# Gate and up product in high and low fp32r parts, with the split of rows and weights on ScalarE and VectorE

## The chip, the cores and the metric

The kernel runs on one core of a Trainium2 chip. The metric is device time in microseconds (us) of one execution. Engines are named as in the profile: PE is TensorE (PEld its weight loads), ACT is ScalarE, DVE is VectorE, POOL is GpSimd, SP is SyncE, which issues the plain DMAs.

## The reference, cut to what matters

Two blocks: an int8 SmoothQuant gated MLP on four sequences of 512 tokens, and a mixture of 32 experts on the 2048 resulting tokens. The change touches the second one alone. Per expert it computes

```
gu = x @ w_gu.T                      # 512 -> 2*192, float32
g, u = split(gu, 2); h = silu(g) * u # 192
acc = acc + h @ w_d.T * ce[:, None]  # 192 -> 512, ce is 0 where the expert wasn't chosen
```

## The kernel before, in words

The first 318 us (the SmoothQuant block, the router, and a table that sorts the chosen tokens by expert) stay as they are. Then comes the expert stage. Its work is cut into tiles of at most 128 token rows of one expert; here there are 68 tiles for 32 experts, and nearly every expert has two of them, one per half of the tokens. Each engine runs a loop of its own over the tiles, in an order written out by hand, two tiles to a trip; semaphores tie the loops together.

For tile i:

- POOL `gather` (L541) fetches the rows by indirect DMA into `got`, three tiles ahead. PE `rows_across` (L919) transposes them into PSUM `pT`, ACT `rows_across` (L699) copies them to `gT`, which lies in the memory of `f_grid`.
- PE `gate_up` (L931) multiplies `gT` with the expert's `wgu`, four chunks of 128, in float32, into `pH`. The profile shows each float32 product as two weight loads and two matmuls, 8 per tile.
- ACT `silu_gate` (L718) and DVE `inner` (L1322, L1323) make the inner rows `hh`; PE `inner_across` (L937, L939) transposes them into `pA`.
- ACT `inner_across` (L714) rounds them to `hT_high` in fp32r, DVE `inner_low` (L1328) subtracts to get `hT_low`. PE `down` (L947 to L953) makes the product out of five fp32r matmuls of 512 columns: high rows by high and low weights, low rows by high weights.
- DVE `row_weights` (L1315, L1307) picks the rows' weights and the index of a later gather. ACT `weigh_rows` writes the target index (`tok_out`, L724), for which it waits until the add of two tiles ago has landed, and the weighted rows (L726). POOL `add_rows` (L554) adds them to the output by an indirect DMA.

Once per expert ACT `high_parts` (L709) rounds the down weights and DVE `low_parts` (L1338, L1340) subtracts. Both look the expert up first: a `value_load` reads `begin_i`, and an `If` skips the work when no expert begins. The weights of four experts lie in a ring that SP refills (L364 to L367) when the last tile of an expert is through.

PE's order in the loop is: transposes of the rows of tile i+1, transposes of the inner rows of i-1, gate and up of i, down of i-1.

Of the kernel before, what the change touches and what calls it, by code (L numbers as in the profile page):

```python
# [27 lines left out]
P = 128  # L28
# [24 lines left out]
def build(nc, x, w1, w2, g_x, g_f, gate_w, gate_up_t, down_t, out):  # L53
# [17 lines left out]
    assert B % 2 == 0 and TILES % 2 == 0 and TILES <= 2 * P and E <= 32 and 2 * FREST == P  # L71
# [3 lines left out]
    with ExitStack() as ctx:  # L75
# [17 lines left out]
        front.prod = sb("f_prod", [P, TT, D])  # L93
# [23 lines left out]
        sg = sb("sg", [P, TT, I])  # L117
        x2n = sb("x2n", [P, TT, D])
# [77 lines left out]
        wgu = sb("wgu", [P, RING, DC, GU])  # L196
# [14 lines left out]
        gT = [carve(DC * P).rearrange("p (c t) -> p c t", c=DC) for q in range(2)]  # L211
# [5 lines left out]
        with ExitStack() as entries_only:  # L217
            x_in = entries_only.enter_context(nc.sbuf_tensor("x_in", [P, B, TT, D], F32))
# [3 lines left out]
        hT_high, hT_low = ([sb(f"hT_{part}{q}", [P, 2, P], F32R) for q in range(2)] for part in ("high", "low"))  # L222
        d_high = sb("d_high", [P, RING, 2, D], F32R)
# [78 lines left out]
        gT_ready = sem("gT_ready")  # L302
        gu_ready = sem("gu_ready")
# [6 lines left out]
        dup_ready = sem("dup_ready")  # L310
        high_ready = sem("high_ready")
# [268 lines left out]
        def _(act_e):  # L580
# [116 lines left out]
            def rows_across(i, q):  # L697
                act_e.wait_ge(gT_filled, i + 1)
                nc.scalar.activation(gT[q], pT[q][:].rearrange("p (c t) -> p c t", c=DC), ACT.Copy).then_inc(gT_ready, 1)  # L699
# [4 lines left out]
            def high_parts(e):  # L704
# [24 lines left out]
            high_parts(0)  # L729
            begin = begins(1)  # L730
# [4 lines left out]
            silu_gate(0, 0)  # L735
            with act_e.Fori(0, trips) as it:
                for i, q in ((2 * it + 1, 1), (2 * it + 2, 0)):
                    inner_across(i - 1, 1 - q)
                    rows_across(i + 1, 1 - q)

                    begin = begins(i + 1)
                    with act_e.If(begin != 0):
                        high_parts(begin - 1)
                    silu_gate(i, q)
                    act_e.wait_ge(wt_ready, i)
# [3 lines left out]
        def _(pe):  # L749
# [172 lines left out]
            def expert_slot(i):  # L922

                e = nc.tensor.value_load(eid_i[0:1, bass.ds(i, 1)], min_val=0, max_val=E - 1)
                return e, nc.tensor.snap(e % RING, min_val=0, max_val=RING - 1)

            def gate_up(i, q, e, slot):
# [466 lines left out]
```

## Time and profile before

| | before |
|---|---|
| median of 3 runs | 666.1 us (661.81 to 666.47) |
| the profiled execution | 666.63 us, of it the span 664.7 us |
| first transposes of inner rows to the last (L937) | 332.6 to 646.7 us, 68 tiles |
| PE busy in the middle of the expert stage | 20.0 of 20 us |
| DVE / ACT / POOL busy there | 9.4 / 10.0 / 13.2 of 20 us |
| granted TensorE clock there | 1.00 |
| DMA share there | 0.95 |

The profiled execution lies at the upper end of the three runs, 0.5 us above their median. Busy shares are of one stretch; a PE that is busy all the time may still be waiting in the small, since the ends of its matmuls are modelled.

### The profile page before, as it was taken

The numbers are of one execution on the slowest core, as the hardware profiler recorded it, in microseconds if no ns is written. First come the engines' busy times: TensorE is split into PE (matmuls) and PEld (weight loads), VectorE is DVE, ScalarE is ACT, GpSimd is POOL, SyncE is SP. The second block draws the span as 40 slices with busy tenths as digits, with TensorE's granted clock in tenths as the row PEclk, the third lists the DMA queues.
The fourth block names the chain that finished last, engine by engine and source line by source line (L and its number), as shares of the span: only waits on it lengthen the run. The fifth ranks groups of instructions, "written<-read, shape, count | busy, mean of one in ns | idle before, by whom it ended". The sixth has DMA issues, their size and how long they took to land.

```text
span 664.7 us, 11848 instructions
## 1 busy us (share of the span) xinstructions
PE 503.2 (76%) x2302; PEld 356.6 (54%) x2311; DVE 341.2 (51%) x966; ACT 305.7 (46%) x596; POOL 294.3 (44%) x261
## 2 busy tenths in 40 slices
PE   2466586767847647135499899999999999899991
PEld 1344545644735526034266467666666666566671
DVE  3548777587486571899233244344433433334430
ACT  2072690565284343046244355545555444445550
POOL 4502463234226220300244556666665664555663
PEclk9659698659578755569599999999999999999997
DMA  7077221033004003000137889999999988789743
GB/s 224 33 266 209 95 86 44 0 107 117 0 0 162 1 8 124 4 0 0 49 73 189 204 219 242 233 238 252 262 244 238 240 209 226 172 204 233 164 56 41
DMA packets 54942, 90.85 MB, mean 137 GB/s; under 512 B 9787, under 2 KB 28219, under 8 KB 54928
## 3 DMA queue, kind: packets, MB, share of 16 engines
q0 software_dynamic: 15792, 33.72, 26.3%
q1 hardware_dynamic: 39136, 56.97, 25.6%
q8 instruction: 6, 0.10, 0.1%
q14 instruction: 8, 0.07, 0.0%
HBM read 68.63 MB, written 27.02 MB: 144 GB/s over the span
## 4 chain that ended last, share of the span: by engine, by line
PE 47%; DVE 14%; issue 12%; DMA 10%; ACT 7%; POOL 5%; POOLq 1%; DVEq 1%; SPq 1%; ACTq 0%
PE pH L931 20%; DMA out_rows<-f_grid,tok_out 7%; PE pT L919 4%; DVE am L1026 3%; PE pT L800 2%; POOL f_grid L464 2%; PE pB L947 2%; PE pB L950 2%; PE pB L952 2%; PE pB L953 2%; PE pB L948 2%; ACT f_grid L612 2%; PE pA L768 2%; PE pB L831 2%; ACT f_qT L628 2%
## 5 line engine op out<-in xcount | busy, mean ns | idle before, releaser
L931 PE MATMUL pH<-wgu,f_grid 128*128 x552 | 194.2, 495 | 0.2
L554 POOL DMA_INDIRECT out_rows<-f_grid,tok_out x68 | 115.2, 1694 | 46.0 <-ACT f_grid L726 21.5
L931 PEld LDWEIGHTS pH<-wgu,f_grid 128*128 128x128 f32 x552 | 100.5, 192 | 59.5 <-issue 5.1
L541 POOL DMA_INDIRECT got<-rows,tok_now x71 | 75.0, 1057 | 97.9 <-PE pT L919 68.4
L1328 DVE TENSOR_TENSOR hT_low<-pA,hT_high 128x256 fp32r<-128x256 f32 x68 | 28.9, 425 | 98.3 <-ACT hT_high L714 93.8
L1322 DVE TENSOR_TENSOR f_grid<-f_grid,pH 128x192 f32<-128x192 f32 x69 | 24.5, 354 | 74.5 <-issue 42.0
L726 ACT ACTIVATE f_grid<-pB,wt 128x512 f32<-128x512 f32 x68 | 46.7, 687 | 20.5 <-PE pB L953 20.4
L919 PE MATMUL pT<-ident,got 128*128 128x128 f32 x284 | 44.0, 278 | 13.6 <-DMA got<-rows,tok_now 10.5
L718 ACT ACTIVATE f_grid<-pH 128x192 f32<-128x192 f32 x69 | 22.6, 327 | 60.6 <-issue 43.6
L919 PEld LDWEIGHTS pT<-ident,got 128*128 128x128 f32 x284 | 35.2, 143 | 26.5 <-DMA got<-rows,tok_now 11.8
L947 PE MATMUL pB<-d_high,hT_high 128*128 x68 | 45.3, 666 | 3.6 <-issue 3.5
L724 ACT ACTIVATE tok_out<-tok_i 128x1 int32 x68 | 13.7, 202 | 69.1 <-DMA out_rows<-f_grid,tok_out 57.2
L699 ACT ACTIVATE f_grid<-pT 128x512 f32<-128x512 f32 x70 | 41.9, 599 | 6.3 <-PE pT L919 6.3
L477 POOL TENSOR_TENSOR b_prod<-b_prod,x_in 128x512 f32<-128x512 f32 x16 | 19.8, 1271 | 46.3 <-DVE b_prod L1077 46.3
L709 ACT ACTIVATE d_high<-wd (+1 forms) x32 | 33.9, 1058 | 13.5 <-issue 7.3
L1338 DVE TENSOR_TENSOR d_low<-wd,d_high (+1 forms) x32 | 22.2, 693 | 28.8 <-issue 27.9
L464 POOL TENSOR_TENSOR f_grid<-w_in,f_s_row 128x512 f32<-128x512 f32 x16 | 19.8, 1274 | 27.7 <-ACT f_s_row L605 27.7
L693 ACT ACTIVATE f_qT<-f_qT,label 128x1024 f16<-128x1024 f16 x16 | 18.4, 1150 | 29.1 <-DVE f_qT L1267 28.7
L905 PE MATMUL pB<-f_grid,f_qT 128*128 128x192 f16 x128 | 16.2, 273 | 20.3 <-ACT f_qT L693 20.3
L714 ACT ACTIVATE hT_high<-pA 128x256 fp32r<-128x256 f32 x68 | 25.6, 377 | 4.3 <-PE pA L939 4.1
L800 PE MATMUL pT<-ident,f_grid 128*128 128x128 f32 x128 | 23.0, 328 | 5.7 <-ACT f_qT L628 5.5
L952 PE MATMUL pB<-d_high,hT_low 128*128 x68 | 26.9, 396 | 0.0
(212 smaller groups left out, 999.8 us busy)
## 6 DMA issues: line engine op xcount, KB each, us to landing
wgu<-in_L_ffn_gate_up_proj SPq DMA_DIRECT2D x128, 192.0 KB
wd<-in_L_ffn_down_proj SPq DMA_DIRECT2D x32, 256.0 KB
w_in<-in_fside_BxS2xS SPq DMA_DIRECT2D x4, 1024.0 KB, 5.7
wd<-in_L_ffn_down_proj SPq DMA_DIRECT2D x32, 128.0 KB
out_rows<-b_prod SPq DMA_DIRECT2D x4, 1024.0 KB, 4.6
rows<-x2n SPq DMA_DIRECT2D x4, 1024.0 KB, 4.2
x_in<-in_x SPq DMA_DIRECT2D x3, 1024.0 KB, 8.4
w_in<-in_ctx SPq DMA_DIRECT2D x4, 512.0 KB, 3.4
```

The source lines that it names most:

```text
L464: pool.tensor_tensor(v.grid[:, 1, t, :], v.w_in[:, t, :], v.s_row[:], ALU.mult).then_inc(v.w_scaled, 1)
L541: pool.indirect_dma_start(out=got[q][:], out_offset=None, in_=rows, in_offset=bass.IndirectOffsetOnAxis(ap=tok_now[q][:, 0:1], axis=0), bo ...
L554: pool.indirect_dma_start(out=out, out_offset=bass.IndirectOffsetOnAxis(ap=tok_out[q][:, 0:1], axis=0), in_=yy[q], in_offset=None, compute ...
L699: nc.scalar.activation(gT[q], pT[q][:].rearrange("p (c t) -> p c t", c=DC), ACT.Copy).then_inc(gT_ready, 1)
L709: nc.scalar.activation(d_high[:, bass.ds(e % RING, 1)], wd[:, bass.ds(e % RING, 1)], ACT.Copy).then_inc(high_ready, 1)
L726: nc.scalar.activation(yy[q], pB[q][:], ACT.Copy, scale=wt[:, bass.ds(i, 1)]).then_inc(y_ready, 1)
L800: mm = nc.tensor.transpose(v.stage[k % 2][:, t * P:(t + 1) * P], v.grid[:, g, t, c * P:(c + 1) * P], ident[:])
L919: mm = nc.tensor.transpose(pT[q][:, c * P:(c + 1) * P], got[q][:, c * P:(c + 1) * P], ident[:])
L931: mm = nc.tensor.matmul(pH[q][:, 0:GU], gT[q][:, c, :], wgu[:, bass.ds(slot, 1), c, :], start=(c == 0), stop=(c == DC - 1))
L947: nc.tensor.matmul(dst, hT_high[q][:, 0, :], d_high[:, bass.ds(slot, 1), 0, :], start=True, stop=False)
L952: nc.tensor.matmul(dst, hT_low[q][:, 0, :], d_high[:, bass.ds(slot, 1), 0, :], start=False, stop=False)
L1328: nc.vector.tensor_tensor(hT_low[q][:], pA[q][:, 0:2 * P].rearrange("p (c t) -> p c t", c=2), hT_high[q][:].bitcast(F32), ALU.subtract).th ...
```

## The change

Gate and up are multiplied as the down product already is. ACT copies the transposed rows to `gT_high` in fp32r, DVE subtracts them from PSUM to `gT_low` (`rows_low`, new). Once per expert ACT rounds the 1536 columns of the gate-up weights to `gu_high` (two buffers), and DVE writes the difference in place over the raw weights (`gu_low`, printed as `gu_raw_then_low`). PE then makes 12 fp32r matmuls of 384 columns in place of 4 float32 products. The gate-up weights are split two tiles ahead, the down weights one tile ahead, and both splits stand behind `silu_gate` and `inner` in their loops, each behind a `value_load` and an `If` of its own. Some tensors of the first block share memory with new ones.

```diff
+            def gate_up_high(e):
                 act_e.wait_ge(weights_ready, e + 1)
                 act_e.sem_inc(passed, 1)
+                nc.scalar.activation(gu_high[:, bass.ds(e % 2, 1)], wgu[:, bass.ds(e % RING, 1)], ACT.Copy).then_inc(gu_high_ready, 1)
+
+            def down_high(e):
                 nc.scalar.activation(d_high[:, bass.ds(e % RING, 1)], wd[:, bass.ds(e % RING, 1)], ACT.Copy).then_inc(high_ready, 1)
+            def high_parts(i):
+                begin = begins(i + 1)
+                with act_e.If(begin != 0):
+                    gate_up_high(begin - 1)
+                begin = begins(i)
+                with act_e.If(begin != 0):
+                    down_high(begin - 1)
...
                     inner_across(i - 1, 1 - q)
                     rows_across(i + 1, 1 - q)
-                    begin = begins(i + 1)
-                    with act_e.If(begin != 0):
-                        high_parts(begin - 1)
                     silu_gate(i, q)
+                    high_parts(i + 1)
                     act_e.wait_ge(wt_ready, i)
                     weigh_rows(i - 1, 1 - q)
...
-            def gate_up(i, q, e, slot):
-                pe.wait_ge(weights_ready, e + 1)
+            def gate_up(i, q, e, slot, side):
+                pe.wait_ge(gu_low_ready, e + 1)
                 pe.wait_ge(gT_ready, i + 1)
+                dst = pH[q][:, 0:GU]
                 for c in range(DC):
-                    mm = nc.tensor.matmul(pH[q][:, 0:GU], gT[q][:, c, :], wgu[:, bass.ds(slot, 1), c, :],
-                                          start=(c == 0), stop=(c == DC - 1))
+                    nc.tensor.matmul(dst, gT_high[q][:, c, :], gu_high[:, bass.ds(side, 1), c, :], start=(c == 0), stop=False)
+                    nc.tensor.matmul(dst, gT_high[q][:, c, :], gu_low[:, bass.ds(slot, 1), c, :], start=False, stop=False)
+                pe.wait_ge(gT_low_ready, i + 1)
+                for c in range(DC):
+                    mm = nc.tensor.matmul(dst, gT_low[q][:, c, :], gu_high[:, bass.ds(side, 1), c, :],
+                                          start=False, stop=(c == DC - 1))
...
+            def rows_low(i, q):
+                dve.wait_ge(gT_ready, i + 1)
+                nc.vector.tensor_tensor(gT_low[q][:], pT[q][:].rearrange("p (c t) -> p c t", c=DC), gT_high[q][:].bitcast(F32),
+                                        ALU.subtract).then_inc(gT_low_ready, 1)
+
+            def gate_up_low(e, number):
+                dve.wait_ge(gu_high_ready, number)
+                dve.sem_inc(passed, 1)
+                nc.vector.tensor_tensor(gu_low[:, bass.ds(e % RING, 1)], wgu[:, bass.ds(e % RING, 1)],
+                                        gu_high[:, bass.ds(e % 2, 1)].bitcast(F32), ALU.subtract).then_inc(gu_low_ready, 1)
...
                     row_weights(i + 1, 1 - q)
                     inner_low(i - 1, 1 - q)
-                    begin = begins(i)
-                    with dve.If(begin != 0):
-                        low_parts(begin - 1, begin)
+                    rows_low(i + 1, 1 - q)
                     inner(i, q)
+                    low_parts(i + 1)
```

On DVE, this is one tile's part of the loop before, from the pick of the row weights (L1315) to the inner rows (L1322, L1323). A lookup shows as TENSOR_LOAD of `begin_i` with its branch.

```order
L1315 SCALAR_TENSOR_TENSOR pick,wt<-iota_e,eid_f,got 128x32
L1307 COPY tok_now<-f_wscale 128x1
L1328 TENSOR_TENSOR hT_low<-pA,hT_high 128x256
L1332 TENSOR_LOAD begin_i
L1356 COMPARE_AND_BRANCH
L1338 TENSOR_TENSOR d_low<-wd,d_high 128x512
L1340 TENSOR_TENSOR d_high<-wd,d_high 64x512
L1356 UNCONDITIONAL_BRANCH
L1322 TENSOR_TENSOR f_grid<-f_grid,pH 128x192
L1323 TENSOR_TENSOR f_grid<-f_grid,pH 128x64
```

The same part of DVE's loop after the change (line numbers are those of the changed kernel):

```order
L1336 SCALAR_TENSOR_TENSOR pick,wt<-iota_e,eid_f,got 128x32
L1349 TENSOR_TENSOR hT_low<-pA,hT_high 128x256
L1358 TENSOR_TENSOR gT_low<-pT,gT_high 128x512
L1343 TENSOR_TENSOR f_grid<-f_grid,pH 128x192
L1344 TENSOR_TENSOR f_grid<-f_grid,pH 128x64
L1353 TENSOR_LOAD begin_i
L1380 COMPARE_AND_BRANCH
L1365 TENSOR_TENSOR gu_raw_then_low<-gu_raw_then_low,gu_high 128x1536
L1383 COMPARE_AND_BRANCH
L1372 TENSOR_TENSOR d_low<-wd,d_high 128x512
L1374 TENSOR_TENSOR d_high<-wd,d_high 64x512
```

The weights' low parts moved from ahead of the inner rows to behind them; a subtraction for every tile (L1358) now stands ahead of the inner rows, and there are two branches, with a lookup ahead of each, where there was one.

On ACT, one tile's part of the loop before, from the rounding of the inner rows (L714) to the weighted rows (L726):

```order
L714 ACTIVATE hT_high<-pA 128x256
L699 ACTIVATE f_grid<-pT 128x512
L702 TENSOR_LOAD begin_i
L742 COMPARE_AND_BRANCH
L709 ACTIVATE d_high<-wd 128x1024
L718 ACTIVATE f_grid<-pH 128x192
L724 ACTIVATE tok_out<-tok_i 128x1
L726 ACTIVATE f_grid<-pB,wt 128x512
```

And after the change:

```order
L734 ACTIVATE hT_high<-pA 128x256
L707 ACTIVATE gT_high<-pT 128x512
L738 ACTIVATE f_grid<-pH 128x192
L710 TENSOR_LOAD begin_i
L725 COMPARE_AND_BRANCH
L717 ACTIVATE gu_high<-gu_raw_then_low 128x1536
L728 COMPARE_AND_BRANCH
L720 ACTIVATE d_high<-wd 128x1024
L744 ACTIVATE tok_out<-tok_i 128x1
L746 ACTIVATE f_grid<-pB,wt 128x512
```

The silu (L738) now comes right behind the copy of the rows, and the weights' high parts stand between it and the target index of the add.

## Rows read from the trace of the kernel before

**Rows 1.** The page: granted TensorE clock in 40 slices of the span
```profile
PEclk9659698659578755569599999999999999999997
```

**Rows 2.** PE's timeline: start, length; the first L919; the 5th, 12th, 49th, 55th L937
```profile
323.91 1.11 PE L919 MATMUL pT<-ident,got 128*128 128x128 f32 x4 [9.79 <-DMA got<-rows,tok_now]
...
350.56 0.27 PE L937 MATMUL pA<-ident,f_grid 128*128 128x128 f32 x1
...
388.62 0.27 PE L937 MATMUL pA<-ident,f_grid 128*128 128x128 f32 x1
...
554.08 0.27 PE L937 MATMUL pA<-ident,f_grid 128*128 128x128 f32 x1
...
587.38 0.27 PE L937 MATMUL pA<-ident,f_grid 128*128 128x128 f32 x1
```

**Rows 3.** PE's timeline through one tile with nothing late
```profile
337.61 2.75 PE L931 MATMUL pH<-wgu,f_grid 128*128 x8
...
339.89 0.69 PE L947 MATMUL pB<-d_high,hT_high 128*128 x1
...
340.42 0.40 PE L948 MATMUL pB<-d_low,hT_high 128*128 x1
...
341.34 0.60 PE L919 MATMUL pT<-ident,got 128*128 128x128 f32 x4
```

**Rows 4.** PE's weight loads of the router's logits, float32, 32 columns moving, clock 0.50
```profile
259.24 2.90 PEld L831 LDWEIGHTS pB<-gwT,x2nT 128*128 128x128 f32 x13
```

**Rows 5.** Timeline round a late PE: inner rows, transposes, gate-up, its silu
```profile
513.18 0.35 DVE L1322 TENSOR_TENSOR f_grid<-f_grid,pH 128x192 f32<-128x192 f32 x1 [2.24 <-ACT f_grid L718]
...
513.59 0.33 PE L937 MATMUL pA<-ident,f_grid 128*128 128x128 f32 x1 [0.18 <-DVE f_grid L1322]
...
514.06 2.84 PE L931 MATMUL pH<-wgu,f_grid 128*128 x8
...
516.94 0.33 ACT L718 ACTIVATE f_grid<-pH 128x192 f32<-128x192 f32 x1 [1.98 <-issue]
```

**Rows 6.** Groups of DVE and ACT by line: xcount, busy us, mean ns, idle before
```profile
L1328 DVE TENSOR_TENSOR hT_low<-pA,hT_high 128x256 fp32r<-128x256 f32 x68 | 28.9, 425 | 98.3 <-ACT hT_high L714 93.8 <-issue 4.6
L1338 DVE TENSOR_TENSOR d_low<-wd,d_high x31 | 21.5, 693 | 27.9 <-issue 27.9
...
L1340 DVE TENSOR_TENSOR d_high<-wd,d_high x31 | 21.2, 685 | 1.0
...
L1055 DVE TENSOR_TENSOR b_grid<-b_grid,pH 128x1024 f32<-128x1024 f32 x4 | 4.9, 1222 | 8.0 <-ACT b_s_row L605 8.0
...
L709 ACT ACTIVATE d_high<-wd x31 | 32.8, 1059 | 8.0 <-issue 7.3
```

**Rows 7.** DVE's timeline behind a wait: with a taken If, and with a skipped one
```profile
579.57 0.42 DVE L1328 TENSOR_TENSOR hT_low<-pA,hT_high 128x256 fp32r<-128x256 f32 x1 [4.67 <-ACT hT_high L714]
...
580.78 0.69 DVE L1338 TENSOR_TENSOR d_low<-wd,d_high  x1 [0.78 <-issue]
...
547.18 0.42 DVE L1328 TENSOR_TENSOR hT_low<-pA,hT_high 128x256 fp32r<-128x256 f32 x1 [1.92 <-ACT hT_high L714]
...
548.67 0.35 DVE L1322 TENSOR_TENSOR f_grid<-f_grid,pH 128x192 f32<-128x192 f32 x1 [1.06 <-ACT f_grid L718]
```

**Rows 8.** Timeline of the output's adds: target indices on ACT, issues on POOL
```profile
474.12 0.20 ACT L724 ACTIVATE tok_out<-tok_i 128x1 int32 x1 [1.90 <-DMA out_rows<-f_grid,tok_out]
...
475.75 1.59 POOL L554 DMA_INDIRECT out_rows<-f_grid,tok_out  x1 [0.33 <-issue]
...
482.65 0.20 ACT L724 ACTIVATE tok_out<-tok_i 128x1 int32 x1 [1.53 <-DMA out_rows<-f_grid,tok_out]
...
507.23 0.69 DVE L1340 TENSOR_TENSOR d_high<-wd,d_high  x1
...
507.35 2.04 POOL L554 DMA_INDIRECT out_rows<-f_grid,tok_out  x1 [0.87 <-issue]
...
572.93 1.59 POOL L554 DMA_INDIRECT out_rows<-f_grid,tok_out  x1 [0.56 <-issue]
```

More of the change, by code:

```diff
@@ L70, in build @@
     RING = 4
[L71 removed]
+    assert TT == DC and B % 2 == 0 and TILES % 2 == 0 and TILES <= 2 * P and E <= 32 and 2 * FREST == P
     rows = nc.dram_tensor("rows", [N + P, ROW], F32, kind="Internal").ap()
@@ L217, in build, with for_entries @@
         with ExitStack() as entries_only:
-            x_in = entries_only.enter_context(nc.sbuf_tensor("x_in", [P, B, TT, D], F32))
+            def for_entries(name, shape):
+                return entries_only.enter_context(nc.sbuf_tensor(name, shape, F32))
+            x_in = for_entries("x_in", [P, B, TT, D])
+            x2n = for_entries("x2n", [P, TT, D])
+            front.prod = for_entries("f_prod", [P, TT, D])
+            sg = for_entries("sg", [P, TT, I])
         hT_high, hT_low = ([sb(f"hT_{part}{q}", [P, 2, P], F32R) for q in range(2)] for part in ("high", "low"))
+        gT_high, gT_low = ([sb(f"gT_{part}{q}", [P, DC, P], F32R) for q in range(2)] for part in ("high", "low"))
+        gu_high = sb("gu_high", [P, 2, DC, GU], F32R)
         d_high = sb("d_high", [P, RING, 2, D], F32R)
@@ L728, in _ @@
             trips = nc.scalar.value_load(trips_i[0:1, 0:1], min_val=1, max_val=TILES // 2)
-            high_parts(0)
-            begin = begins(1)
+            gate_up_high(0)
             rows_across(0, 0)
             rows_across(1, 1)
-            with act_e.If(begin != 0):
-                high_parts(begin - 1)
+            down_high(0)
             silu_gate(0, 0)
+            high_parts(1)
             with act_e.Fori(0, trips) as it:
@@ L939, in inner_across, with down @@
                 nc.tensor.transpose(pA[q][:, P:2 * P], hh[q][:, P:2 * P], ident[:]).then_inc(hT_filled, 1)
-            def down(i, q, e, slot):
+            def down(i, q, e, slot, side):
                 pe.wait_ge(low_ready, 2 * e + 2)
@@ L1341, in low_parts @@
                                         d_high[0:FREST, bass.ds(e % RING, 1), 1, :].bitcast(F32), ALU.subtract).then_inc(low_ready, 1)
+            def low_parts(i):
+                begin = begins(i + 1)
+                with dve.If(begin != 0):
+                    gate_up_low(begin - 1, begin)
+                begin = begins(i)
+                with dve.If(begin != 0):
+                    down_low(begin - 1, begin)
             trips = nc.vector.value_load(trips_i[0:1, 0:1], min_val=1, max_val=TILES // 2)
@@ L1345, in _ @@
             next_index(1, 1)
-            low_parts(0, 1)
+            gate_up_low(0, 1)
             row_weights(0, 0)
+            rows_low(0, 0)
             row_weights(1, 1)
+            rows_low(1, 1)
+            down_low(0, 1)
             inner(0, 0)
+            low_parts(1)
             with dve.Fori(0, trips) as it:
```

19 lines of the change are left out of this document (8 added, 11 removed).

## The prediction

> **What bounds the kernel now.** I read the page first, then PE's timeline, then who waits for whom in the expert stage. The change touches nothing ahead of that stage, so all of it is decided between 319 and 650 us. The clock row [rows 1] stands at 9 (0.9 and over) for nearly all of this stage: PE runs at the 2.4 GHz level there, and products can be priced at that level. Next I took the start of the inner transposes (L937) of every tile as the beat of the loop. Between the 12th and the 49th they take (554.08 - 388.62)/37 = 4.47 us a tile; from the first (332.6 us) to the 5th 4.48; from the 55th to the last (646.7 us) 4.57 [rows 2]. Together that is 242.7 us for 54 tiles, 4.495 each, **8.99 us for a pair** of tiles, which is one expert. The 13 tiles in between, 5th to 12th and 49th to 55th, take 38.1 and 33.3 us: there the adds to the output queue up one behind the other. I let these 13 stand as they are, since faster products don't shorten an add.
>
> In a tile with nothing late PE goes without a gap: gate and up 2.28 us to the start of the down product, down 1.45 us to the transposes [rows 3], and some 0.65 us of transposes, together 4.39. So PE is the first bound. A second one is almost as near. The odd tiles' add goes from one target index on ACT over POOL and the DMA to the next: 474.12 to 475.75 to 482.65 us, 1.63 + 6.90 = **8.53 us for a pair** [rows 8]; ACT is idle 1.5 to 1.9 us ahead of each of these, the rows say for the DMA. Whatever PE gains, a pair can't come under about 8.5.
>
> **The change, part by part.**
>
> *PE.* Before, the eight float32 halves start (2.28 - 0.03)/7 = 0.32 us apart. The fp32r products of 512 columns stand (341.34 - 340.42)/4 = 0.23 us apart [rows 3], 0.213 of it the columns at 2.4 GHz. For 384 columns that is 0.160 + 0.02 = 0.18. Could the weight load be the longer part? 13 float32 loads with only 32 columns behind them take 2.90 us at clock 0.50 [rows 4], 0.22 each, so 0.11 at full clock: no. New: 12 x 0.18 = 2.16 us against 8 x 0.32 = 2.57. PE gains 0.41 us a tile and its own beat would be 3.97, 7.94 a pair. From the first gate-up start to its silu I take 2.88 us [rows 5] less the 0.41 and the shorter last product (0.16 in place of 0.32; some 0.12 of it shows), 2.35.
>
> [...]
>
> *ACT.* The row copy only changes its type. New is 1536 columns of high parts per expert: 1024 columns take 1.059 us [rows 6]; at the same slope as from 512 (about 0.6), 1536 take 1.48. That is 0.74 us a tile on an engine half idle; its busy time doesn't matter, its place does.
>
> *DVE.* New is `rows_low`, 512 columns out of PSUM: between 0.425 for 256 and 1.222 for 1024 [rows 6], so 0.70, and 0.74 with its gap. Once per expert come 1536 columns of low parts: 512 take 0.693 and the slope is 1.04 ns a column, so 1.76.
>
> *The lookups.* A lookup with a taken `If` behind a wait costs time in which DVE does nothing: from the start of L1328 to L1338 there are 1.21 us, 0.78 of them idle and put down to issue [rows 7]; that is about the shortest of the 31. With a skipped `If` the trace has only an upper bound, 1.49 us from L1328 to L1322 [rows 7], and there the silu was what came last. Before, this lookup stood behind `inner_low`, ahead of the silu's own result, under PE's gate-up. Now both engines look up right behind the silu and the inner rows, twice. ACT has just waited for PE there, so its sequencer can't have run ahead; I take 1.2 us to the first taken one.
>
> *The loop that results.* In an even tile the next expert's gate-up weights are split. Start at its silu and follow who waits:
>
> - silu to `gu_high` 1.2, `gu_high` 1.48, handover 0.05
> - `gate_up_low` on DVE 1.76 + 0.04
> - queued behind it on DVE: row weights 0.36, `inner_low` 0.42 + 0.04, `rows_low` 0.74
> - then the inner rows of the odd tile, which PE waits for: 513.18 to 513.59 = 0.41; transposes to gate-up 0.47 [rows 5]
> - gate and up 2.35 to the next even silu
>
> Sum 9.32 us for a pair. Without DVE's queue PE would be at 7.94 and the inner rows would be wanted some 1.3 us earlier; so the gain of 0.8 is used up and 0.3 more is lost. PE's down product of the even tile waits in the same queue, for `inner_low`, and ends at about the same time.
>
> The odd tile has a loop of the same kind over the down weights: silu to `d_high` 1.2 plus a skipped lookup, 1.06, 0.05, the two subtractions 1.44, then the same 0.36, 0.46, 0.74, 0.41, 0.47, 2.35. With the skipped one at nothing that is 8.54, with 1.03 (1.49 less the 0.46 of `inner_low`) 9.57. I take the middle, 9.06, under the even loop; the upper end goes into the range.
>
> *The rest.* The first product is no later: its weights are split by 319 + 1.5 + 1.8 = 322 us, while the first gathered rows are transposed at 323.9 [rows 2]. The slice from 316 to 332 us has a 5 in the clock row [rows 1]; at half the clock 12 x 0.36 against 8 x 0.64 saves 0.8. The last three tiles begin no expert and run at PE's beat: 3 x 0.42 = 1.3 saved. SP, POOL and the bytes moved are as before.
>
> *Sum*, against the profiled execution of 666.6 us, which is 0.5 over the median: 27 pairs x (9.32 - 8.99) = +8.9, less 2.1, gives 673.4. I say **673 us**, 1% slower.
>
> **The rivals.**
>
> *The relief arrives.* If the sequencers run ahead through the lookups, the chain from the silu to `gu_high` is only the silu's 0.33 us and the even loop 8.45; the odd one falls below it. Then the add of the odd tiles binds at 8.53: 27 x (-0.46) - 2.1 = -14.5, 652 us. For it: in this trace ACT often goes from the target index through to L709 without a gap, with a lookup between. Against it: all 31 lookups on DVE show idle time of the issue kind, 27.9 us in all [rows 6], and the new ones stand behind a wait that is really waited for. Half of the effect (0.6 us) gives 8.9 or so, 662 us. If the adds didn't bind either, PE's 7.94 would give 666.6 - 28.4 - 2.1 = 636; the idle time ahead of both target indices speaks against that [rows 8].
>
> *Both loops are longer.* Skipped lookup at its bound and 1.5 us for the taken one: even loop 9.62, odd loop 9.87. That is 27 x 0.88 - 2.1 = +21.7, 688 us. It decides from the point where silu to `d_high` is over 1.9 us.
>
> *The subtraction on DVE against POOL's issues.* While L1340 ran, an add's issue took 2.04 us in place of 1.59, and L1340 its normal 0.69 [rows 8, 6]. The 1.76 us of `gate_up_low` meet the gather's issue, at most 0.5 us longer, and POOL has time for it while 9.3 binds: no cost. The mechanism as a full lock instead: whichever is second stands still; the gather starts shortly ahead of the subtraction, which then begins 0.8 us later in the even loop, 10.1 us, 27 x 1.13 - 2.1 = +28, 695 us. This is what the Trainium skill states in "SBUF — State Buffer", section "SBUF: two separate sides": the shared port pair is an exclusive lock and the loser fully blocks. By that rule one of the two had to stand still at 507 us; the trace shows one slowed by 0.45 and the other not at all.
>
> *The change doesn't do what it says.* That fp32r at 384 columns runs at the float32 rate would need 0.21 us or more a product; the row of 512 columns at 0.23 leaves no room for it.
>
> **How the numbers follow.** Even loop as summed, 9.1 to 9.6 (667 to 681 us): 0.5. Lookups partly or fully hidden, 650 to 667 us: 0.33, and of this 0.25 lies under 659. Longer loops, 681 to 690: 0.12. The lock or something not seen, over 690 or under 650: 0.05. The range of 8 in 10 goes from 652 (the add's bound) to 686. The three runs spread by 0.7%, so under 1% there is no telling from no change. Faster by over 1% (under 659.4): 0.25. Within 1%: 0.33, since the likeliest case begins inside it. Slower by over 1% (over 672.8): 0.42.
>
> **What would show it.** In the changed profile: the 12 products start 0.18 us apart. DVE's idle time ahead of the inner rows (74.5 us for L1322 before) nearly vanishes, while PE waits for them ahead of the inner transposes in odd tiles. A gap of some 0.8 us put down to issue stands between the silu and `gu_high`. ACT no longer waits for the DMA ahead of the target index in undisturbed pairs. A pair takes 9.1 to 9.6 us, and the 13 queued tiles some 71 us as before. Wrong is the forecast if ACT goes from the silu to `gu_high` without a gap: then the add's wait stays and pairs are 8.5. Wrong in the other direction it is if `d_high` comes over 2 us behind its silu.

## The result and the profile after

The changed kernel takes 717.1 us (median of 10 runs, 700.5 to 722.6), the kernel before 661.7 in the same session (10 runs, 654.2 to 666.5). The ratio is 1.0689, 95% interval 1.0600 to 1.0778: 7% slower. (The ratio compares undisturbed runs alone, the medians take all runs.) Forecast were 673 us and at most 686, so the sign was that of the likeliest case and the size was far off.

The profiled execution took 705.4 us, its span 703.4. Its page, part 1 and two rows of part 2, beside [rows 1]:

```profile
PE 481.5 (68%) x2578; PEld 394.5 (56%) x2587; DVE 435.6 (62%) x1068; ACT 348.7 (50%) x628; POOL 299.5 (43%) x261
...
PE   3375669487486451638878878797787887878881
...
PEclk9588895698686555888989899999999999999996
```

The clock is still at 8 or 9 in the expert stage (granted clock 0.96 between 340 and 640 us, 1.00 before), while PE's busy time in that stretch falls from 289.4 to 239.5 of 300 us: the stage is slower because PE now stands idle. The starts of the inner transposes (here L958) give the stage from first to last as 322.5 to 684.7, 362.2 us, against 314.1 before [rows 2]. The median pair of tiles takes **10.66 us against 8.92**. By the sum of the prediction, the 27 pairs with nothing queued take 10.65 us each on average against 8.99, which is 44.8 of the 48.1 us; the 13 queued tiles take the other 3.3. (That the span grew by only 38.7 comes from the stage's start, which lies between 322 and 333 us in the profiled executions of this study, for either kernel.)

PE's timeline of a tile with nothing late, to hold against [rows 3]:

```profile
500.18 0.27 PE L958 MATMUL pA<-ident,f_grid 128*128 128x128 f32 x1
...
500.75 0.34 PE L948 MATMUL pH<-gu_high,gT_high 128*128 x1
500.93 0.34 PE L949 MATMUL pH<-gu_raw_then_low,gT_high 128*128 x1
...
501.81 0.87 PE L952 MATMUL pH<-gu_high,gT_low 128*128 x4
502.52 0.40 PE L968 MATMUL pB<-d_high,hT_high 128*128 x1
...
504.11 0.27 PE L958 MATMUL pA<-ident,f_grid 128*128 128x128 f32 x1
```

The products start 0.18 us apart and the tile takes 504.11 - 500.18 = 3.93 us (0.18 and 3.97 were forecast). Such is every second tile. The next one takes 510.51 - 504.11 = 6.40. Here it is, with a whole pair around it, on all four engines:

```profile
507.46 0.15 DVE L1328 COPY tok_now<-f_wscale 128x1 int32 x1
507.58 0.50 PE L968 MATMUL pB<-d_high,hT_high 128*128 x1 [0.98 <-DVE d_high L1374]
508.62 1.05 POOL L549 DMA_INDIRECT got<-rows,tok_now  x1 [2.94 <-DMA out_rows<-f_grid,tok_out]
509.61 0.67 ACT L746 ACTIVATE f_grid<-pB,wt 128x512 f32<-128x512 f32 x1
509.97 1.59 POOL L562 DMA_INDIRECT out_rows<-f_grid,tok_out  x1 [0.30 <-issue]
510.02 0.65 PE L935 MATMUL pT<-ident,got 128*128 128x128 f32 x4 [1.02 <-issue]
510.51 0.27 PE L958 MATMUL pA<-ident,f_grid 128*128 128x128 f32 x1
511.92 0.15 DVE L1328 COPY tok_now<-f_wscale 128x1 int32 x1
513.04 0.33 ACT L738 ACTIVATE f_grid<-pH 128x192 f32<-128x192 f32 x1 [1.24 <-PE pH L952]
513.07 1.05 POOL L549 DMA_INDIRECT got<-rows,tok_now  x1 [1.50 <-DVE tok_now L1328]
514.43 1.59 POOL L562 DMA_INDIRECT out_rows<-f_grid,tok_out  x1 [0.31 <-issue]
514.80 1.06 ACT L720 ACTIVATE d_high<-wd  x1 [1.43 <-issue]
516.30 0.69 DVE L1372 TENSOR_TENSOR d_low<-wd,d_high  x1 [2.40 <-issue]
517.74 0.25 DVE L1336 SCALAR_TENSOR_TENSOR pick<-iota_e,eid_f,got 128x32 f32<-128x32 f32 x1
517.98 0.42 DVE L1349 TENSOR_TENSOR hT_low<-pA,hT_high 128x256 fp32r<-128x256 f32 x1
518.45 0.50 PE L973 MATMUL pB<-d_high,hT_low 128*128 x1 [0.37 <-DVE hT_low L1349]
520.49 0.65 PE L935 MATMUL pT<-ident,got 128*128 128x128 f32 x4 [1.30 <-issue]
520.98 0.27 PE L958 MATMUL pA<-ident,f_grid 128*128 128x128 f32 x1
```

Two things are to be seen. First the chain of the pair, 510.51 to 520.98: silu at 513.04, `d_high` 514.80, `d_low` 516.30, `inner_low` ends 518.40, and then **2.09 us to the row transposes (L935)**, whose idle time is put down to issue. Between the down product and L935 stands the top of PE's loop with its two expert lookups, for which its sequencer has no time until the last wait of the down product is over. (Of the 2.09 us, 0.46 are the last two products of the down product: so far apart stand L973 and L935 in the tile without the top of the loop.) Second POOL: the gather (L549) goes out 1.00 us after the end of the index copy (L1328), 512.07 to 513.07, and the add (L562) stands queued behind it, though ACT had its rows ready at 509.61 + 0.67 = 510.28. The add goes out 4.15 us late. At 508.62 the row names the DMA, but in the kernel the gather waits for no add, and the distance from the copy's end, 507.61, is again 1.01: here too it was the index. Of the 54 gathers between 340 and 640 us, 38 go out 0.97 to 1.04 us after the end of an index copy (12 of 64 before). From the weighted rows' end to the add's issue it takes 3.87 us on average there, 2.07 before.

PE's waits of the same stretch, by line:

```profile
L935 PE MATMUL pT<-ident,got 128*128 128x128 f32 x219 | 35.7, 287 | 30.5 <-issue 27.8 <-DMA got<-rows,tok_now 2.7
L958 PE MATMUL pA<-ident,f_grid 128*128 128x128 f32 x54 | 15.2, 281 | 0.0
```

### The profile page after: what moved, and what is told of

Read it like the earlier page. It is cut to its first block, busy times and chain, and to the rows that moved or that the text cites. A ratio compares the mean times of both kernels' runs of the same rounds, so it can differ in the third digit from the quotient of the medians.

```text
span 703.4 us, 13658 instructions
## 1 busy us (share of the span) xinstructions
PE 481.5 (68%) x2578; PEld 394.5 (56%) x2587; DVE 435.6 (62%) x1068; ACT 348.7 (50%) x628; POOL 299.5 (43%) x261
## 4 chain that ended last, share of the span: by engine, by line
PE 26%; issue 19%; DVE 16%; DMA 13%; ACT 10%; POOL 7%; DVEq 4%; ACTq 3%; POOLq 1%; SPq 0%
DMA out_rows<-f_grid,tok_out 11%; PE pH L948 3%; PE pH L949 3%; PE pH L952 3%; PE pT L935 2%; DVE am L1047 2%; ACT gu_high L717 2%; DVEq L1353 2%; POOL f_grid L472 2%; ACTq L710 2%; PE pT L816 2%; ACT f_qT L636 2%; ACT f_grid L620 2%; PE pB L847 1%; DMA got<-rows,tok_now 1%
## 5 line engine op out<-in xcount | busy, mean ns | idle before, releaser
L562 POOL DMA_INDIRECT out_rows<-f_grid,tok_out x68 | 120.6, 1773 | 41.8 <-ACT f_grid L746 21.2
L549 POOL DMA_INDIRECT got<-rows,tok_now x71 | 74.4, 1048 | 143.8 <-DMA out_rows<-f_grid,tok_out 72.6
L948 PE MATMUL pH<-gu_high,gT_high 128*128 x276 | 103.2, 374 | 0.1
L949 PE MATMUL pH<-gu_raw_then_low,gT_high 128*128 x276 | 97.7, 354 | 0.0
L1365 DVE TENSOR_TENSOR gu_raw_then_low<-gu_raw_then_low,gu_high (+1 forms) x32 | 56.4, 1762 | 38.8 <-ACT gu_high L717 35.9
L935 PE MATMUL pT<-ident,got 128*128 128x128 f32 x284 | 46.7, 289 | 46.6 <-issue 33.9
L935 PEld LDWEIGHTS pT<-ident,got 128*128 128x128 f32 x284 | 34.0, 145 | 66.8 <-issue 47.7
L952 PE MATMUL pH<-gu_high,gT_low 128*128 x276 | 61.2, 344 | 0.0
L948 PEld LDWEIGHTS pH<-gu_high,gT_high 128*128 128x128 f32 x276 | 55.1, 200 | 0.7 <-issue 0.7
L949 PEld LDWEIGHTS pH<-gu_raw_then_low,gT_high 128*128 128x128 f32 x276 | 55.3, 201 | 0.0
L717 ACT ACTIVATE gu_high<-gu_raw_then_low (+1 forms) x32 | 47.8, 1493 | 14.8 <-issue 7.6
L952 PEld LDWEIGHTS pH<-gu_high,gT_low 128*128 128x128 f32 x276 | 51.4, 196 | 0.0
L1358 DVE TENSOR_TENSOR gT_low<-pT,gT_high 128x512 fp32r<-128x512 f32 x70 | 48.0, 686 | 3.8 <-ACT gT_high L707 2.2
L707 ACT ACTIVATE gT_high<-pT 128x512 fp32r<-128x512 f32 x70 | 41.8, 597 | 5.8 <-PE pT L935 5.8
L738 ACT ACTIVATE f_grid<-pH 128x192 f32<-128x192 f32 x69 | 23.2, 336 | 43.1 <-PE pH L952 39.0
```

Of the source, the lines that this page charges most:

```text
L549: pool.indirect_dma_start(out=got[q][:], out_offset=None, in_=rows, in_offset=bass.IndirectOffsetOnAxis(ap=tok_now[q][:, 0:1], axis=0), bo ...
L562: pool.indirect_dma_start(out=out, out_offset=bass.IndirectOffsetOnAxis(ap=tok_out[q][:, 0:1], axis=0), in_=yy[q], in_offset=None, compute ...
L707: nc.scalar.activation(gT_high[q][:], pT[q][:].rearrange("p (c t) -> p c t", c=DC), ACT.Copy).then_inc(gT_ready, 1)
L717: nc.scalar.activation(gu_high[:, bass.ds(e % 2, 1)], wgu[:, bass.ds(e % RING, 1)], ACT.Copy).then_inc(gu_high_ready, 1)
L935: mm = nc.tensor.transpose(pT[q][:, c * P:(c + 1) * P], got[q][:, c * P:(c + 1) * P], ident[:])
L948: nc.tensor.matmul(dst, gT_high[q][:, c, :], gu_high[:, bass.ds(side, 1), c, :], start=(c == 0), stop=False)
```

## The experiments

Every ratio is to the kernel before, run in the same session. Each change in ratio below is against 1.0689; 0.01 is 6.6 us. Some of the ratios that are compared come from different sessions, and their intervals reach about 0.01 to either side. "Pair" is the median pair of tiles in the profiled execution (8.92 before, 10.66 after).

**First round: lookups and order.** My theory after the first look was the lookups: PE's two, and two each on ACT and DVE behind the silu and the inner rows.

`pe_lookups_ahead`: PE looks nothing up at the top of the loop. Both expert numbers are looked up in the pass before, ahead of its second down product, and carried in registers:

```diff
-                first, second = expert_slot(i - 1), expert_slot(i)
+                first = slots(nc.tensor.snap(next_first, min_val=0, max_val=E - 1))
+                second = slots(nc.tensor.snap(next_second, min_val=0, max_val=E - 1))
...
-                third = expert_slot(i + 1)
+                e_third = expert_at(i + 1)
+                third = slots(e_third)
+                nc.tensor.reg_mov(next_first, e_third)
+                nc.tensor.reg_mov(next_second, expert_at(i + 2))
```

> The changed kernel with one difference on PE: the expert numbers of the next trip are looked up ahead of the second down product and kept in two registers, so that none is looked up at the top of the loop. Theory 1 (PE's two lookups at the loop's top are exposed, because the odd tile's down product now waits for its low rows: 2.07 us from that wait's end to the row transposes): a pair of tiles falls from 10.4 to between 9.0 and 9.4 us, the time from 717 to 675 to 690 us, and the transposes stand under 0.9 us behind that wait's end. Rival (DVE's queue, as my prediction summed it, holds PE up at the inner transposes in any case): under 5 us gained, PE waits elsewhere.

Measured: 700.0 us, ratio 1.0504 (1.0417 to 1.0591), pair 10.04. PE's idle time ahead of L935 between 340 and 640 us falls from 30.5 to 4.7 us:

```profile
L935 PE MATMUL pT<-ident,got 128*128 128x128 f32 x224 | 35.9, 285 | 4.7 <-DMA got<-rows,tok_now 3.9 <-issue 0.8
```

So the lookups at the top of the loop did hold PE, and taking them away was worth 0.6 us a pair. The theory's 675 to 690 us and its pair of 9.0 to 9.4 were missed: what is late next stands close behind.

`loads_ahead`, ACT's and DVE's two lookups of a tile ahead of silu and inner rows instead of behind:

```diff
+                    far, near = begins(i + 2), begins(i + 1)
                     silu_gate(i, q)
-                    high_parts(i + 1)
+                    high_parts(far, near)
```

> The changed kernel with both begin numbers loaded ahead of the wait of the silu (ACT) and of the inner rows (DVE); only the branches stay behind. If the two lookups behind the odd silu cost 1.4 us of idle ACT as the profile has it: silu to the down weights' high parts falls from 1.76 to about 0.9 us, a pair by 0.7 to 0.9, the time to 690 to 697 us. If it is PE's own sequencer alone that binds, or the split weights' busy time: within 5 us of 717.

Measured: 691.2 us, 1.0372 (1.0285 to 1.0459), pair 10.18. The time is as expected. `d_high` now stands 0.40 us behind its silu, less than the 0.9 expected, and still the pair fell by 0.48 only, not by 0.7 to 0.9.

`down_split_back`, the down parts split where the kernel before does it, ahead of silu and inner rows, gate-up parts behind:

```diff
+                    down_part(begins(i + 1))
                     silu_gate(i, q)
-                    high_parts(i + 1)
+                    gate_up_part(begins(i + 2))
```

> The changed kernel with the split of the down weights back where it stood: ahead of the silu on ACT, ahead of the inner rows on DVE, each with its own lookup there; the gate-up weights' split stays behind. If the order on ACT (silu, two lookups, high parts 1.06, then target index, weighted rows and rounding of the inner rows) is what makes the odd down product late: it starts without a wait, PE runs ahead again and hides its own lookups too, and the time falls to 665 to 685 us. If the amount of work on DVE (0.74 a tile and 1.76 an expert more) binds: over 700 us.

Measured: 698.0 us, 1.0473 (1.0393 to 1.0553), pair 10.38. It lies between the two answers, 665 to 685 and over 700.

`order_and_lookups`, all three at once, with PE's edit as above:

```diff
+                    far, near = begins(i + 2), begins(i + 1)
+                    down_part(near)
                     silu_gate(i, q)
-                    high_parts(i + 1)
+                    gate_up_part(far)
```

> The three together: down split back ahead of silu and inner rows, begin numbers loaded ahead of the waits, PE's expert numbers a trip ahead. If waits and lookups are the whole loss, the loop comes down to the add of the odd tiles (8.53 us a pair in the trace of before) or PE's 7.9: 645 to 660 us, under the kernel before. If the added work itself binds (DVE), it stays at 670 or over.

Measured: 710.4 us, 1.0659 (1.0577 to 1.0741), pair 10.78: next to nothing gained, where 645 to 660 us were expected. Its timeline shows one reason:

```profile
479.55 0.69 DVE L1369 TENSOR_TENSOR gT_low<-pT,gT_high 128x512 fp32r<-128x512 f32 x1
480.75 0.33 ACT L737 ACTIVATE f_grid<-pH 128x192 f32<-128x192 f32 x1 [1.23 <-PE pH L955]
482.05 0.69 DVE L1383 TENSOR_TENSOR d_low<-wd,d_high  x1 [1.81 <-issue]
...
483.49 0.35 DVE L1354 TENSOR_TENSOR f_grid<-f_grid,pH 128x192 f32<-128x192 f32 x1
...
483.90 0.33 PE L961 MATMUL pA<-ident,f_grid 128*128 128x128 f32 x1 [1.60 <-DVE f_grid L1354]
```

With its two lookups DVE is 1.81 us without work, now ahead of the inner rows: the silu was ready at 481.08, the rows begin at 483.49, and PE waits 1.60. In this pair the two lookups and the down parts, all ahead of the inner rows, make PE wait.

**Second round: one lookup a tile and engine, carried in registers.** `carried` keeps the order of the change:

```diff
-                begin = begins(i + 1)
+                begin = nc.scalar.snap(far, min_val=0, max_val=E)
                 with act_e.If(begin != 0):
                     gate_up_high(begin - 1)
...
+            def next_begin(i):
+                nc.scalar.reg_mov(near, nc.scalar.snap(far, min_val=0, max_val=E))
+                nc.scalar.reg_mov(far, begins(i))
```

> The changed kernel in its own order, with one lookup a tile on each of PE, ACT and DVE in place of three a pair (PE) and two a tile (ACT, DVE): the numbers are carried over in registers, and the next is looked up behind the long operations. If a lookup costs its engine's sequencer about 1 us wherever it stands behind a wait, and the loss is mostly lookups: high parts of the down weights stand under 0.9 us behind the silu, no gap of 2 us ahead of PE's row transposes, a pair under 9.2 us, time 665 to 680 us. If the place of the splits or the work itself is the loss: 690 us or more.

Measured: 689.0 us, 1.0428 (1.0316 to 1.0540), pair 9.95. The 665 to 680 us and the pair under 9.2 were missed. `carried_down_back` also puts the down parts ahead of silu and inner rows:

```diff
+                    down_part()
                     silu_gate(i, q)
                     gate_up_part()
-                    down_part()
                     next_begin(i + 3)
```

> As carried, with the split of the down weights ahead of the silu on ACT and ahead of the inner rows on DVE as in the kernel before. If lookups and place are two separate losses: 10 to 20 us under carried, 650 to 665 us, near the kernel before or under it. If only the lookups counted: equal to carried within 5 us. If DVE's row (subtractions ahead of the inner rows) binds now: over carried.

Measured: 683.2 us, 1.0363 (1.0235 to 1.0491), pair 9.53; expected were 650 to 665, and the gain over `carried` lies within the intervals. `rows_low_behind` is that with `rows_low` behind the inner rows on DVE:

```diff
-                    rows_low(i + 1, 1 - q)
                     down_part(0)
                     inner(i, q)
+                    rows_low(i + 1, 1 - q)
```

> As carried_down_back, with the low parts of the rows (0.69 us a tile) behind the inner rows on DVE in place of ahead of them. If DVE's queue ahead of the inner rows holds PE's inner transposes: faster than carried_down_back by 5 to 15 us. If the low rows are then late for the last four gate-up products: equal or slower.

Measured: 688.6 us, 1.0427 (1.0311 to 1.0543); no gain. `weights_not_split` is the changed kernel without the two long split instructions, ACT's and DVE's. It multiplies by expert 0's high part and by the raw weights, so its values are not the reference's:

```diff
                 with dve.If(begin != 0):
-                    gate_up_low(begin - 1, begin)
+                    dve.wait_ge(gu_high_ready, begin)
+                    dve.sem_inc(gu_low_ready, 1)
```

> The changed kernel, but the gate-up weights of all experts but the first are not split (the semaphores are only raised; the products use expert 0's high parts and the raw weights as low parts, so the values aren't the reference's). Order, lookups, row split, down split and the 12 fp32r products stay. ACT does 1.48 us and DVE 1.76 us less per expert. If the splits' work were the loss, a pair would fall by about 1.5 us or more, to 665 to 675 us. If order and lookups are the loss, the odd tile's chain stays and the time is 695 us or more.

Measured: 697.8 us, 1.0530 (1.0410 to 1.0650), pair 10.50. The splits themselves are about 0.016 of the 0.069 (the intervals overlap). Lookups (0.026) and splits together leave more than a third open; the theory "the lookups are it" had fallen. `carried_down_back` shows what is left, POOL and the adds:

```profile
ACT tok_out L751 <- DMA out_rows<-f_grid,tok_out: 68.8, 43, 4.3
POOL got L549 <- DMA out_rows<-f_grid,tok_out: 48.5, 13, 4.2
POOL got L549 <- DVE tok_now L1347: 34.6, 12, 5.0
```

(Waits between 340 and 640 us: total, times, longest.) As said above, the gather's code has no wait for the adds, which the second line names; 29 of the 60 gathers go out 1.0 us after an index copy. The gather's two lines in the kernel before:

```profile
POOL got L541 <- DVE tok_now L1307: 3.9, 2, 2.2
POOL got L541 <- DMA out_rows<-f_grid,tok_out: 2.9, 1, 2.9
```

There the copy ended at 482.15 us, 0.2 ahead of PE's transposes, for which the gather waits as well (the pair at 482 us). In the changed kernel the copy is written by `row_weights` at the top of the next tile, behind the 1.76 us of `gate_up_low` or the 1.44 of `down_low`.

**Third round: the index.** `index_ahead` is `carried_down_back` and moves `row_weights`, and the index that it writes, ahead of the long subtraction:

```diff
                 for i, q in ((2 * it + 1, 1), (2 * it + 2, 0)):
-                    row_weights(i + 1, 1 - q)
...
                     inner(i, q)
+                    row_weights(i + 2, q)
                     gate_up_part()
```

> As carried_down_back, and VectorE does the next tile's row weights, and with them the index of the gather behind it, ahead of the low parts of the gate-up weights instead of behind them. Theory (with the lookups out, GpSimd's gather is issued late since its index stands behind a 1.76 us instruction on VectorE, and the add behind it is late too): 672 to 678 us against 683. Rival (the gather is not waited for, and the row weights now delay the weights' low parts by 0.4 us): 683 to 690 us.

Measured: 661.9 us (4 runs), beside 665.2 for the kernel before on that chip; better than the 672 to 678 of the theory. Repeated with more runs:

> index_ahead once more, with more rounds: lookups carried in registers, the down product's parts ahead of silu and the inner rows, row weights and index ahead of the gate-up low parts. Expected as in its first 4 runs, 0.98 to 1.005 times the kernel before, 652 to 668 us.

Measured: 661.5 us, **0.9922 (0.9861 to 0.9983)**, pair 8.74. One move took 0.044, more than any other, and the version is 0.8% faster than the kernel before. `index_alone` is the same move in the changed kernel, all else as it is:

> The changed kernel with one edit: VectorE does the row weights and the gather's index for tile i+2 behind tile i's inner rows and ahead of the weights' low parts; lookups and the order of the splits stay. Theory A (the gather's late index is a cause by itself): 690 to 700 us, some 20 us less than 717. Theory B (the lookups hold the loop anyway, since VectorE's own two lookups and TensorE's two stay; the index is hidden until they go): 708 to 717 us. If it comes to 665 us, the index was all of it and the lookups nothing.

Measured: 692.5 us, 1.0445 (1.0358 to 1.0533), pair 10.13: a cause by itself. Its timeline of POOL, and its waits between 340 and 640 us with those of the changed kernel under them:

```profile
500.90 1.05 POOL L549 DMA_INDIRECT got<-rows,tok_now  x1 [1.01 <-PE pT L935]
502.52 1.78 POOL L562 DMA_INDIRECT out_rows<-f_grid,tok_out  x1 [0.57 <-issue]
```

```profile
POOL got L549 <- PE pT L935: 69.8, 41, 2.7
...
ACT tok_out L744 <- DMA out_rows<-f_grid,tok_out: 5.0, 4, 1.4
```

```profile
POOL got L549 <- DMA out_rows<-f_grid,tok_out: 66.9, 20, 4.5
...
ACT tok_out L744 <- DMA out_rows<-f_grid,tok_out: 35.2, 23, 3.3
...
POOL got L549 <- DVE tok_now L1328: 21.1, 13, 2.2
```

The gather waits for PE again, as before the change, and ACT's wait for the adds ahead of the output's index falls from 35.2 to 5.0 us. ACT does `hT_high`, which the down product needs, behind that wait. From the weighted rows' end to the add's issue it takes 2.24 us on average in place of 3.87.

The move also takes 0.25 us of row weights off DVE's path. `row_weights_alone` (on `index_alone`) and `back_row_weights_alone` (on `index_ahead`) keep that and leave the index late:

```diff
                                                accum_out=wt[:, bass.ds(i, 1)]).then_inc(wt_ready, 1)
-                next_index(i + 2, q)
...
+                    next_index(i + 3, 1 - q)
                     inner_low(i - 1, 1 - q)
```

> As index_alone, but only the row weights stand ahead of the weights' low parts; the gather's index is written where the changed kernel writes it, behind the low parts. Theory (the late index holds GpSimd, whose adds stand behind the gather): 707 to 718 us, as the changed kernel. Rival (the row weights on VectorE's own path were what cost): 690 to 697 us, as index_alone.

> As index_ahead, but only the row weights stand ahead of the gate-up low parts; the gather's index is written behind them, as in carried_down_back. Theory (late index): 678 to 686 us. Rival (the row weights on VectorE's path): 658 to 667 us.

Measured: 712.4 us, 1.0712 (1.0535 to 1.0889), and 679.6 us, 1.0296 (1.0191 to 1.0401). Both are where they were without the move, the second clear of `index_ahead`'s 0.9922, the first only just clear of `index_alone` (up to 1.0533). **A copy of one element per partition, 0.15 us, set late, is the difference.** The adds follow the index as well: from weighted rows to the add's issue it takes 3.72 and 3.02 us with the late index, as in the changed kernel (3.87) and `carried_down_back` (3.11), and 2.24 and 2.46 with the early one.

**The prices again, and the kernel before.** `back_not_split` leaves the gate-up splits out of `carried_down_back`, `index_no_split` out of `index_ahead`, both with the edit of `weights_not_split` and its wrong values:

> As carried_down_back, but without the splits of the gate-up weights behind expert 0's: TensorE multiplies by expert 0's high part and by the raw weights where their low part should stand, so the gate-up values are wrong from the second expert on, and the instructions, waits and loads are otherwise the same. Theory (with the lookups out, the split instructions are what is left of the loss, 1.49 us of ScalarE and 1.76 us of VectorE for each of some 56 tiles): 650 to 665 us. Rival (what is left is order, the add's round trip and the transfers): 675 us or more.

> As index_ahead, but without the splits of the gate-up weights behind expert 0's (expert 0's high part and the raw weights are multiplied, so gate-up values are wrong from the second expert on). Theory (with lookups and index out of the way TensorE works 37 of 40 us, and the adds' way to memory and back sets the rest, so the split instructions are hidden): 650 to 660 us, within 8 us of index_ahead. Rival (the splits still hold the loop): 635 to 648 us.

Measured: 663.5 us, 1.0003 (0.9951 to 1.0054), which is 0.036 less with the late index; and 653.9 us, 0.9893 (0.9803 to 0.9984), which is 0.003 less with the early one, within the intervals. The splits (1.49 us of ACT, 1.76 of DVE) cost by what stands behind them, not by their length; ACT's and DVE's share were not run apart.

`before_more_lookups` adds one unused lookup on ACT behind the silu and one on DVE behind the inner rows to the kernel before; `before_carried` gives that kernel carried lookups; `before_carried_index` moves its row weights too:

```diff
                     silu_gate(i, q)
+                    unused = begins(i + 2)
```

```diff
-                    begin = begins(i)
+                    begin = nc.vector.snap(ahead, min_val=0, max_val=E)
...
                     inner(i, q)
+                    nc.vector.reg_mov(ahead, begins(i + 1))
```

```diff
-                    row_weights(i + 1, 1 - q)
...
                     inner(i, q)
+                    row_weights(i + 2, q)
```

> The kernel before with nothing but one more lookup a tile on ScalarE (behind silu, ahead of the output's index) and one on VectorE (behind the inner rows), where the changed kernel has its second lookups; the values are not used. Theory (a lookup costs where its engine's next work waits for it, and VectorE has slack behind the inner rows in the kernel before): plus 0 to 8 us, 658 to 668 us. Rival (any lookup of about 1 us ends in the time, 70 tiles times 1 us on a chain): plus 30 us or more.

> The kernel before with one edit: each engine looks a tile's expert (TensorE) or its new-expert mark (ScalarE, VectorE) up in SBUF once, behind the tile's urgent work, and carries it in registers to where it is used. Theory (a lookup at the top of a step costs its engine's sequencer about 1 us, and the kernel before hid PE's two under its gate-up product): ScalarE's and VectorE's lookups stand ahead of silu and of the inner rows in the kernel before too, but there the product of 3.2 us hides them, so the time is within 1% of the kernel before, 652 to 666 us. Rival (the lookups cost the kernel before as well): 640 to 650 us.

> before_carried, and VectorE does the row weights and the index for tile i+2 behind tile i's inner rows instead of at the top of the next tile. Theory (in the kernel before TensorE has no idle time in full tiles, and no long instruction stands ahead of the index): within 0.5% of before_carried, 655 to 662 us. Rival (the gather and the add behind it are late in the kernel before too): 645 to 653 us.

Measured: 1.0046 (0.9984 to 1.0109), 0.9928 (0.9866 to 0.9989) and 0.9981 (0.9923 to 1.0039). The kernel before has cover for more lookups (0.5%, at most 1.1% by the interval); carrying them brings it about 5 us. So the best version of the change and the best of the kernel before are level: put in the right order the faster products cost nothing, and bring nothing that these runs can tell.

## Why the prediction was wrong

**PE's products: right.** Spacing 0.18, tile 3.93, as above.

**The new instructions: right.** `gate_up_low` 1.76 us, `gu_high` 1.49 (1.48 forecast), `rows_low` 0.69 (0.70).

**The loop's sum: wrong, and it is the odd loop that binds.** The odd loop was put at 9.06, the even one at 9.32 as the binding one. The pair of the timeline above, 10.47, goes round the odd one, by the same steps:

| step | forecast | measured |
|---|---|---|
| inner transposes to silu | 2.82 | 2.53 |
| silu to `d_high` | 1.72 | 1.76 |
| `d_high` | 1.06 | 1.06 |
| handover to DVE | 0.05 | 0.44 |
| two subtractions | 1.44 | 1.44 |
| row weights, `inner_low` | 0.82 | 0.66 |
| from there to the next inner transposes | 1.15 | 2.58 |
| sum | 9.06 | 10.47 |

The last row is the failed step. I had `rows_low` and the inner rows there, 0.74 + 0.41 on DVE. In fact PE is what is late: 2.09 us to L935 and 0.49 on. DVE's queue, which was to hold PE at the inner transposes, never does: PE's idle time ahead of L958 is 0.0 us between 340 and 640 us. I priced lookups on ACT and DVE with care and had no term for PE's own two. Before, the transposes followed the down product without a gap (341.34 in [rows 3]), so the two were covered, I take it under the gate-up product; with the down product waiting for its low rows, nothing covers them. `pe_lookups_ahead` confirmed that they cost, 0.6 us a pair. The handover of 0.05 was too small by 0.4 as well. It is 0.43 to 0.44 in 22 of 26 cases, and 0.43 in `loads_ahead` too, where the lookups stand elsewhere; what it consists of wasn't tried.

**"POOL has time for it": wrong, and worth as much.** In the part on DVE's queue I gave row weights 0.36 us as a term and didn't name who waits for the index written with them. The gather waits for the index, the add stands behind the gather in POOL's queue, ACT waits for an older add to land ahead of the next output index, and `hT_high` stands behind that on ACT. (The pair of the table doesn't show this cause: ACT has no wait ahead of its target index at 515.83. The one before it does, 0.90 us at 506.30.) `index_alone` took 0.024 off the ratio; with the lookups out of the way 0.044. The two causes cover each other: whichever is taken away alone, the other is late next (carried lookups alone 0.026, index alone 0.024, both, with the down parts moved back, 0.077).

**Lookups at 1.2 us: in half of the cases.** `d_high` came 1.76 us after its silu with a skipped one ahead (median of the trace 1.72), as the middle of my bounds had it; so the sign that I had named for a forecast too low, over 2 us, stayed away while the forecast was too low. `gu_high` came 0.37 and 1.13 us behind its silu in the two even tiles of the timeline: in the first the silu had no wait behind the row copy, and I take it that the sequencer had run ahead. The median of the trace is 0.39, where I had 1.2. The even loop, which I took for the binding one at 9.32, is therefore shorter than I had it.

**The queued tiles:** 5th to 12th 41.7 us, 49th to 55th 33.0, together 74.7 against the 71.4 that I let stand. The last three tiles' gain didn't come (13.3 us against 13.2 before).

**The rivals.** The relief, 8.5 us a pair, came near only in `index_ahead_again`, 8.74 (8.62 and 8.66 in the two versions without the splits), where ACT again waits for the adds (62.2 us between 340 and 640 us, 57.2 before). That no version's median pair came under the adds' bound of 8.53 [rows 8] fits it, and would be why PE's 0.4 us a tile are worth nothing; no run took the adds away to show it. "Both loops are longer" was the right direction; its 9.87 for the odd loop took 1.03 for the skipped lookup and still had nothing for PE's.

**The lock: I misread the row, and the effect is real.** Of [rows 8] I said that the add's issue took 0.45 us longer and so was only slowed. But it shared no more than 507.92 - 507.35 = 0.57 us with L1340. Two adds of the changed kernel, and the subtractions beside them:

```profile
499.51 1.59 POOL L562 DMA_INDIRECT out_rows<-f_grid,tok_out  x1 [0.31 <-issue]
499.73 1.76 DVE L1365 TENSOR_TENSOR gu_raw_then_low<-gu_raw_then_low,gu_high  x1 [0.94 <-ACT gu_high L717]
...
520.35 1.76 DVE L1365 TENSOR_TENSOR gu_raw_then_low<-gu_raw_then_low,gu_high  x1 [0.97 <-ACT gu_high L717]
520.44 3.14 POOL L562 DMA_INDIRECT out_rows<-f_grid,tok_out  x1 [0.30 <-issue]
```

An issue that begins 0.09 us after the subtraction takes 3.14 us, 1.55 more, nearly all of the 1.67 that they share; one that begins 0.22 ahead of it takes its 1.59, and the subtraction its 1.76. That fits half of what the Trainium skill says in "SBUF — State Buffer", section "SBUF: two separate sides", that the loser is blocked in full: POOL is when it comes second; DVE, when second, was not. The forecast had at most 0.5 us for such a delay, and only for the gather. It is not what made most of the time: in `index_ahead_again` the gathers fall under the subtraction more often (their mean issue is 1.46 us against 1.05), and that kernel is the faster one.

**Open:** how the 0.069 splits between the two causes has no single answer, since they overlap. Why `down_split_back` alone gains 0.022, though DVE then has its lookup ahead of the inner rows, was not followed up. How much of the lock is in the 0.016 of the splits wasn't tried either.

## What to carry to other kernels

When a long instruction is put into an engine's queue, list everything behind it up to the next wait, the small index copies and semaphores above all, and follow each to the queue that it releases: a 0.15 us copy set 2 us late held a gather, the add behind it and a third engine. In these runs lookups and loop branches were free only as long as their engine had work queued; ask for every engine, the one that you speed up first, what covers them after the change. And where two causes stand on one loop, one experiment that undoes one of them shows less than its price: undo them together before a theory is dropped.

## What was not expected of the hardware

- With two lookups and the loop's branch on PE between them, the next transpose came 2.02 to 2.10 us after the end of the low rows that the down product waits for, in most odd tiles, and up to 2.27; of that 0.46 us are two products, and the value loads are 0.3 us each. On DVE two lookups took 1.81 us (`order_and_lookups`).
- POOL's DMA issue stands still while a subtraction of VectorE with both operands in SBUF is under way, but only if the subtraction began first: 3.14, 3.06 and 2.91 us in place of 1.59 for the add at 520.44, 434.85 and 413.49 us, 2.01 in place of 1.05 for a gather (490.18 in `index_ahead_again`). Begun first, by as little as 0.01 us (424.38), it took 1.59. One add that began 0.03 us after the subtraction (624.68) took 1.59 too.
- POOL's gather went out about 1 us after the end of what released it: 1.00 and 1.01 behind an index copy (513.07, 508.62 us), 0.99 behind a transpose (500.90 in `index_alone`, the transposes ending at 499.91).
- fp32r products of 384 columns stand 0.177 us apart (500.75 to 501.81, six of them), float32 ones 0.32 with two passes [rows 3].
